# Decay attention in two passes, and a new order of work in the loops over quads of heads

**Profiler page.** The page is one execution under the profiler, slowest core; times in us unless marked ns, Lnnn a source line. Parts: engine busy times, 40 slices in busy tenths (PEclk is TensorE's granted clock), DMA queues, the critical chain, the costliest instruction groups (busy, mean ns, idle before and its releaser), DMA issues. The chain is left out here.

```text
span 2179.3 us, 29565 instructions
## 1 busy us (share of the span) xinstructions
PE 1633.6 (75%) x9342; PEld 1302.6 (60%) x9342; DVE 1108.1 (51%) x3249; ACT 745.5 (34%) x2049; POOL 331.4 (15%) x388
## 2 busy tenths in 40 slices
PE   2999848998688777707949898349999857877365
PEld 1887737776577455605738687338787745555233
DVE  4778462222665677521126544532323258886777
ACT  0233211111111788402213243331212136776343
POOL 4000024000530000140044100330000041200000
PEclk8999959999899999658989999569999969999788
DMA  6100027665210000026831000221222030000001
GB/s 209 61 0 0 0 52 254 205 212 164 63 44 0 2 2 2 23 87 188 250 102 49 1 1 23 112 80 66 118 78 103 25 107 11 21 1 1 1 0 39
DMA packets 73001, 150.12 MB, mean 69 GB/s; under 512 B 17600, under 2 KB 30656, under 8 KB 69824
## 3 DMA queue, kind: packets, MB, share of 16 engines
q1 hardware_dynamic: 53696, 101.62, 14.4%
q0 software_dynamic: 9984, 27.28, 3.9%
q10 hardware_dynamic: 9216, 19.93, 2.7%
HBM read 103.69 MB, written 42.99 MB: 67 GB/s over the span
## 5 line engine op out<-in xcount | busy, mean ns | idle before, releaser
L1889 ACT ACTIVATE a_pr<-a_pr,a_negmax 128x256 f32<-128x256 f32 x256 | 127.0, 499 | 44.8 <-DVE a_negmax L1944 41.5
L2577 PE MATMUL x_p_g<-x_xT,x_wf 128*128 128x320 f32 x512 | 141.1, 437 | 1.5 <-ACT x_xT L2606 1.5
L2589 PE MATMUL x_p_o<-x_wp,x_hT 128*128 128x256 f32 x640 | 140.3, 380 | 1.1 <-DVE x_hT L2643 1.1
L2589 PEld LDWEIGHTS x_p_o<-x_wp,x_hT 128*128 128x128 f32 x640 | 120.9, 190 | 19.1 <-DVE x_hT L2643 3.0
L123 PE MATMUL x_p_o<-x_w,x_hT 128*128 128x256 f32 x448 | 111.4, 391 | 20.7 <-DVE x_hT L954 13.7
L2618 ACT ACTIVATE x_r<-x_p_g 128x320 f32<-128x320 f32 x128 | 56.0, 437 | 200.7 <-PE x_p_g L2577 200.7
L2577 PEld LDWEIGHTS x_p_g<-x_xT,x_wf 128*128 128x128 f32 x512 | 98.3, 192 | 42.3 <-issue 3.3
L2643 DVE TENSOR_TENSOR x_hT<-x_r 128x320 f32<-128x320 f32 x128 | 63.0, 492 | 103.3 <-ACT x_r L2618 103.3
L2358 ACT ACTIVATE a_pr<-a_pr,a_negmax 128x128 f32<-128x128 f32 (+1 forms) x256 | 113.3, 447 | 6.3 <-DVE a_negmax L2456 3.1
L115 PE MATMUL x_p_g<-x_xT,x_w 128*128 128x256 f32 x448 | 109.5, 388 | 1.5 <-ACT x_xT L913 1.5
L123 PEld LDWEIGHTS x_p_o<-x_w,x_hT 128*128 128x128 f32 x448 | 80.4, 189 | 42.3 <-DVE x_hT L954 21.4
(11 more groups left out here) (475 smaller groups left out, 3730.4 us busy)
## 6 DMA issues: line engine op xcount, KB each, us to landing
x_w<-L_ffn_experts SPq DMA_DIRECT2D x32, 512.0 KB, 3.7
x_w<-L_ffn_experts SPq DMA_DIRECT2D x56, 256.0 KB, 2.7
slot_results<-x_y ACTq DMA_DIRECT2D x56, 256.0 KB, 2.3
x_xin<-slots SPq DMA_DIRECT2D x48, 256.0 KB, 2.9
slots<-a_zeros SPq DMA_DIRECT2D x8, 1024.0 KB, 11.0
x_wf<-L_ffn_c_fc SPq DMA_DIRECT2D x8, 1024.0 KB, 4.8
x_wp<-L_ffn_c_proj SPq DMA_DIRECT2D x8, 1024.0 KB, 6.9
x_w<-L_ffn_experts SPq DMA_DIRECT2D x24, 257.0 KB, 3.9
```

The costliest lines, as they stand in the source:

```text
L1889: a.activation(pr[n % 2][:, r, t, :], pr[n % 2][:, r, t, :], ACT.Exp, bias=negmax[n % 2][:, r, t:t + 1], accum_out=rsum[b % 2][:, t, h:h + 1])
L2577: last = pe.matmul(p_g[n % GB][:, 0:HALF], wf[p][:, c, f * P:(f + 1) * P], xT[p][:, c, half * HALF:(half + 1) * HALF], start=(c == 0), sto ...
L2589: last = pe.matmul(p_o[t % 2][:], hT[:, f, t * P:(t + 1) * P], wp[p][:, f, :], start=(f == 0), stop=(f == FC - 1))
```

**Timings so far.**

| | us |
|---|---|
| median of 3 runs | 2195.78 (2192.71 to 2196.62) |
| profiled execution | 2181.0, span 2179.3 |
| window 1840 to 1905 (decay loop): PE / DVE / ACT busy | 52.01 / 53.32 / 47.37 of 65 |
| window 815 to 870 (latent loop): PE / DVE / ACT busy | 41.05 / 39.50 / 45.31 of 55 |
| decay: one copy of a turned head, DVE / ACT | 0.686 / 0.593 |
| latent: one copy of a turned head, DVE / ACT | 0.553 / 0.482 |
| latent: eight scans of a quad with both negations, start to start of the last negation | 806.42 to 809.04 |
| latent: values, then scores of a quad, busy on PE | 0.86 and 0.94 |

**Task.**

```python
q = proj(Wq, bq)
k = proj(Wk, bk)
v = proj(Wv, bv)
attn_scores = jnp.einsum('bhqd,bhkd->bhqk', q, k) / jnp.sqrt(jnp.float32(D))
...
attn_scores = attn_scores * decay_mask[None]
attn_probs = jax.nn.softmax(attn_scores, axis=-1)
out = jnp.einsum('bhqk,bhkd->bhqd', attn_probs, v)
out = out.transpose(0, 2, 1, 3).reshape(B, S, H * D)
return jnp.einsum('bse,fe->bsf', out, Wo) + bo
```

**Modification.** In the decay layer all projections move into a first pass over the sequences, with queries, keys and values of all eight held in SBUF; the value tile is zeroed by GpSimd, and ScalarE instead of VectorE writes the values into it. The negation of the maxima moves to GpSimd. In the latent layer the negation goes away: the scan computes the negated score and its minimum, and the exponential has scale -1. In both loops the scores run two quads ahead and stand behind the values of the present quad, VectorE scans quad n+1 ahead of its copies for quad n, and the two engines swap heads: ScalarE copies heads 0 and 1, VectorE heads 2 and 3.

```diff
 decay_attention
-        vz = [sb(f"vz{p}", [P, ST, H // 2, 2 * GROUP_ROWS]) for p in range(2)]
+        vz = sb("vz", [P, B, ST, H // 2, 3 * HD])
...
 gpsimd
                 gather(0)
                 gather(1)
-                normalise(0)
-                normalise(1)
-                for b in range(B):
-                    if b + 2 < B:
-                        normalise(b + 2)
+                g.memset(vz[:], 0.0).then_inc(zeroed, 1)
+                for b in range(B):
                     rstd_of(g, sh, mv, rstd, var, rst, b + 1)
                     if b + 2 < B:
                         g.wait_ge(added, b + 1)
...
+                def negate(n):
+                    for half in range(2):
+                        mine = slice(2 * half, 2 * half + 2)
+                        g.wait_ge(max_ready, 2 * n + half + 1)
+                        g.tensor_scalar(negmax[n % 2][:, mine, :], most[n % 2][:, mine, :], -1.0, None, ALU.mult
+                                        ).then_inc(neg_ready, 1)
...
+                for n in range(N):
+                    if n + 1 < N:
+                        negate(n + 1)
+                    if n % QUADS == 0 and n >= 1:
+                        widen(n // QUADS - 1)
...
 tensor
+                for b in range(B):
+                    e = b % 2
+                    pe.wait_ge(xn_ready, b + 1)
+                    turn(pe, p_in[e], xn, sh.ident[:]).then_inc(turned, 1)
+                    pe.wait_ge(xT_ready, b + 1)
...
                 def scores(n):
...
-                    if n >= 1:
-                        pe.wait_ge(neg_ready, 2 * n)
+                    else:
+                        pe.wait_ge(max_ready, 2 * n)
...
                 scores(0)
+                scores(1)
                 for n in range(N):
                     b, j = divmod(n, QUADS)
-                    if n + 1 < N:
-                        scores(n + 1)
-                    turn_probs(n, 0)
-                    turn_probs(n, 1)
...
-                    turn_probs(n, 2)
-                    turn_probs(n, 3)
...
-                    values(n)
+                    for r in range(R):
+                        turn_probs(n, r)
+                    values(n)
+                    if n + 2 < N:
+                        scores(n + 2)
+                    if b >= 1 and j == 0:
...
+                        turn_sums(b - 1)
+                    if b >= 1 and j == 2:
+                        output(b - 1)
...
 scalar
                     exps(n, 0)
                     exps(n, 1)
+                    for r in range(2):
+                        a.wait_ge(t_ps, n * R + r + 1)
+                        a.copy(prT[:, r, :], p_t[r % 2][:]).then_inc(t_ready_a, 1)
                     if j == 0 and b >= 1:
                         context(b - 1)
-                    if b + 1 < B and j < 3:
-                        (turned_rows, queries, keys)[j](b + 1)
-                    for r in (2, 3):
-                        a.wait_ge(t_ps, n * R + r + 1)
-                        a.copy(prT[:, r, :], p_t[r % 2][:]).then_inc(t_ready_a, 1)
...
 vector
+                for b in range(B):
+                    for k in range(K):
+                        combine(b, k)
+                    measure(b)
...
+                    normalise(b)
+                    if b >= 1:
+                        odd_queries(b - 1)
+                odd_queries(B - 1)
...
+                masked_max(0, 0)
+                masked_max(0, 1)
                 for n in range(N):
                     b, j = divmod(n, QUADS)
-                    masked_max(n, 0)
-                    masked_max(n, 1)
...
+                    if n + 1 < N:
+                        masked_max(n + 1, 0)
+                        masked_max(n + 1, 1)
+                    if b >= 1 and j == 0:
+                        reciprocals(b - 1)
+                    if b >= 1 and j == 1:
+                        divide(b - 1)
+                    if b >= 1 and j == 3:
                         add_out(b - 1)
...
-                    copy_turned(n, 0)
-                    copy_turned(n, 1)
...
+                    copy_turned(n, 2)
+                    copy_turned(n, 3)
 latent_attention (the same order in its loop, and)
-                            v.tensor_tensor_reduce(pr[n % 2][:, r, cols], p_s[r][:, cols], mask[:, cols], float(LAT) ** -0.5,
-                                                   NEG, ALU.add, ALU.max, accum_out=most[n % 2][:, r, t:t + 1])
-                    v.drain()
-                    v.tensor_scalar(negmax[n % 2][:, 2 * half:2 * half + 2, :], most[n % 2][:, 2 * half:2 * half + 2, :],
-                                    -1.0, None, ALU.mult).then_inc(neg_ready, 1)
+                            v.tensor_tensor_reduce(pr[n % 2][:, r, cols], p_s[r][:, cols], mask[:, cols], -float(LAT) ** -0.5,
+                                                   -NEG, ALU.add, ALU.min, accum_out=negmax[n % 2][:, r, t:t + 1])
+                    v.drain().then_inc(neg_ready, 1)
```

More of the change, by code:

```diff
@@ L1679, in decay_attention @@
         bqp, bvx, borow = sb("bqp", [P, 2, DC]), sb("bvx", [P, DC, P]), sb("borow", [P, D])
-        qe, qo, kT = ([sb(f"{n}{p}", [P, DC, S]) for p in range(2)] for n in ("qe", "qo", "kT"))
-        vz = [sb(f"vz{p}", [P, ST, H // 2, 2 * GROUP_ROWS]) for p in range(2)]
+        qe, qo, kT = (sb(n, [P, B, DC, S]) for n in ("qe", "qo", "kT"))
+        vz = sb("vz", [P, B, ST, H // 2, 3 * HD])
         pr = [sb(f"pr{p}", [P, R, ST, S]) for p in range(2)]
@@ L1685, in decay_attention @@
         rsum = [sb(f"rsum{p}", [P, ST, H]) for p in range(2)]
[L1686 to L1691, removed]
+        rden = sb("rden", [P, ST, H])
+        rwide = gathered[0][:, 0:ST, :].rearrange("p t (h d) -> p t h d", d=HD)
+        ctx_raw, cT = xn, xT
+        bank = [ctx.enter_context(nc.psum_tensor(f"{name}_bank{i}", [P, 512], F32)) for i in range(8)]
+        pair = lambda i: bank[i][:].rearrange("p (a s) -> p a s", a=2)
+        p_bo = bank[6][:, 0:D]
+        p_in, p_q, p_k, p_v = ([pair(4 * e + i) for e in range(2)] for i in range(4))
+        p_s, p_t, p_c, p_x = [pair(r) for r in range(R)], [bank[4], bank[5]], pair(6), pair(7)
         came = [sem(f"gathered{p}") for p in range(2)]
-        (consts, bo_ps, bo_ready, biased, added, var, rst, xn_ready, turned, xT_ready, q_ps, qe_ready, qo_ready, k_ps, k_ready,
-         v_ps, v_ready) = (sem(n) for n in (
-             "consts", "bo_ps", "bo_ready", "biased", "added", "var", "rst", "xn_ready", "turned", "xT_ready", "q_ps",
+        (consts, bo_ps, bo_ready, biased, zeroed, added, var, rst, xn_ready, turned, xT_ready, q_ps, qe_ready, qo_ready, k_ps,
+         k_ready, v_ps, v_ready) = (sem(n) for n in (
+             "consts", "bo_ps", "bo_ready", "biased", "zeroed", "added", "var", "rst", "xn_ready", "turned", "xT_ready", "q_ps",
              "qe_ready", "qo_ready", "k_ps", "k_ready", "v_ps", "v_ready"))
-        s_ps, neg_ready, exp_ready, t_ps, t_ready_v, t_ready_a, o_ps, ctx_read = (sem(n) for n in (
-            "s_ps", "neg_ready", "exp_ready", "t_ps", "t_ready_v", "t_ready_a", "o_ps", "ctx_read"))
+        s_ps, max_ready, neg_ready, exp_ready, t_ps, t_ready_v, t_ready_a, o_ps, ctx_read = (sem(n) for n in (
+            "s_ps", "max_ready", "neg_ready", "exp_ready", "t_ps", "t_ready_v", "t_ready_a", "o_ps", "ctx_read"))
         rden_ready, rwide_ready, r_ps, ctx_ready, out_ps, out_read, wmean_read = (sem(n) for n in (
@@ L1747, in _, with widen @@
+                def widen(b):
+                    g.wait_ge(rden_ready, b + 1)
+                    g.tensor_copy(rwide, rden[:].unsqueeze(3).broadcast_to([P, ST, H, HD])).then_inc(rwide_ready, 1)
+                negate(0)
+                for n in range(N):
[3 more added lines that the diff above has]
+                        widen(n // QUADS - 1)
+                widen(B - 1)
             @block.tensor
             def _(pe):
+                pe.wait_ge(consts, 1)
@@ new lines, in _ @@
+                for c in range(DC):
+                    last = pe.matmul(p_bo, bvx[:, c, :], Wo[:, c, :], start=(c == 0), stop=(c == DC - 1))
+                last.then_inc(bo_ps, 1)
+                for b in range(B):
[3 more added lines that the diff above has]
+                    pe.wait_ge(xT_ready, b + 1)
+                    if b >= 2:
+                        pe.wait_ge(qe_ready, b - 1)
+                        pe.wait_ge(qo_ready, b - 1)
+                    for c in range(DC):
+                        last = project(pe, p_q[e][:, c, :], Wq, xT, c * P)
+                    last.then_inc(q_ps, 1)
+                    if b >= 2:
+                        pe.wait_ge(k_ready, b - 1)
+                    if b == 1:
+                        pe.wait_ge(bo_ready, 1)
+                    for c in range(DC):
+                        last = project(pe, p_k[e][:, c, :], Wk, xT, c * P)
+                    last.then_inc(k_ps, 1)
+                    if b >= 2:
+                        pe.wait_ge(v_ready, b - 1)
```

(168 more changed lines are left out.)

52 lines of the change are left out of this document (9 added, 43 removed).

**Forecast.** The prediction took a circle of VectorE's scans and copies with TensorE's values and scores to bound both loops. Its terms, -40 + 47 + 11 = +18 us, rounded to +15, gave 2211 us, range 2186 to 2232.

**Outcome.** The kernel now needs 2.2% more time.

The changed kernel took 2244.86 us (median of 4 runs, 2237.02 to 2247.79) against 2196.2 us: a ratio of 1.0219, 95% interval 1.0191 to 1.0247. It is slower by 48.7 us, beyond the upper end of the forecast range of 2186 to 2232 us.

The account below looks back on a forecast made before the run.

Parts of the forecast that it names:

- The circle: Both loops: VectorE's scans and copies, then values and scores in series, set a quad at 6.9 us (decay), 5.8 to 5.9 (latent).
- The rival that it named: Both loops: ScalarE sets the pace, 5.8 us a quad (decay) and 5.1 (latent), about 2155 us; chance of faster 0.20.
- TensorE's durations inside the circle: Decay loop: values 1.0 us and most of the scores with handovers 1.15 us a quad, within a 6.9 us quad.
- the forecast was +11 us: Latent loop: a quad of about 5.8 to 5.9 us instead of 5.5, making the loop 11 us longer than before.
- The first pass: Decay layer, ahead of its loop: the first exponential moves from 1774.9 to about 1822 us, 47 later.
- seven steps of 7.2 us and 5 of zeroing: Decay layer's first pass: GpSimd needs 7.2 us a sequence, seven steps some 50 us, behind about 5 us of zeroing.
- What the loop gives back: Decay loop: ternary work falls into VectorE's idle time and the loop takes about 221 us, 40 less.
- Rounding: Whole kernel: the sum of +18 us was rounded down to +15, as the handovers were estimates.

**Why the forecast had the right direction and too small a size.**

**The main cause of the measured outcome.** There are two losses and one return. The decay layer's first pass takes 77.6 us instead of 31.0 up to the first exponential, and the loop gives back only 32 of these 46: with the pass moved alone the kernel took 2211.3 us, 15 more than before. On top of that the new order of work costs 33 us: 24 in the latent layer (2221.05 us with that layer put back, against 2244.86) and 10 in the decay layer (2221.05 against 2211.31). Its fault is one line: the scores of quad n+2 stand behind the values of quad n on TensorE, and the values behind VectorE's last copy, so VectorE waits for them, 72.3 and 68.3 us in the two loops. With the scores put ahead of the values, and nothing else changed, the kernel took 2147.45 us, 97 less.

**The circle: right.** The forecast said that VectorE would be bound in a circle of scans, copies, values and scores, longer than ScalarE's own work. Where TensorE ran the values and scores at the full clock, a quad without extra work took 6.73 us from scan to scan in the decay loop (from 1967.73 to 1974.46 us in the trace) and 5.5 in the latent one, and 7.4 and 6.2 where a division or an output sum came in between. The mean over the four quads of a sequence at the full clock is 7.1 and 5.9 us; the forecast had 6.9 and 5.8 to 5.9. The rival that it named, ScalarE setting the pace at 5.8 and 5.1 us a quad, came true only with the scores ahead of the values (5.7 and 4.9).

**The step that failed: TensorE's durations inside the circle.** The forecast took values (1.0 us) and most of the scores (1.15 with handovers) from the trace of before, where the granted clock was 0.97 in the middle of both loops. It kept them for an order in which TensorE waits 0.9 to 2.8 us for VectorE's copies in every quad of the decay loop. After the change the clock was 0.87 and 0.88 over the latent and the decay loop; a quad's scores took 1.97 us where it stood mostly at 1.2 GHz (mean 0.56) and 1.15 where it stood at 2.4 GHz. The size can be counted quad by quad in the profiled execution. Every quad with a granted clock of 1.00 took the shortest time of its kind: 6.73 us without extra work in the decay loop, 6.93 with reciprocals, 7.40 with a division or an output sum, and 5.5, 5.7 and 6.2 in the latent loop. In the decay loop 15 quads were longer than that, in the latent loop 17, each with a granted clock below 1.00, and together they were 17.8 and 16.1 us longer (about 0.5 us of this is a small operation on the ternary weights). Without this the decay loop would have taken 220.7 us, where the forecast had 221, and the latent loop 182.2, where it had about 187. So by this count the lower clock, which the forecast put at nothing, is the whole miss of 17.6 us in the decay loop and more than the miss of 11.8 us in the latent one, where the forecast was +11 us and the trace shows +22.8.

The Trainium skill, in "TensorE: Matmul & The Clock Gate", section "HAM oscillation — how this bites in real kernels", describes a loop whose waits for transfers throttle the clock again in every turn. This trace shows the like for TensorE's waits for VectorE, with 0.87 and 0.88 in place of 0.96 and 0.94, and with the scores ahead of the values, where most of these waits are gone, the clock was 0.98 and 0.97. But the price above is an estimate from one trace, as no run changed the clock and kept the order. Why the clock fell in some turns and not in others stays open.

**The first pass: right in size, with one term that was not named.** The forecast moved the first exponential by 47 us; the trace has 46.6. Its terms, seven steps of 7.2 us and 5 of zeroing, make 55, and it gave no reason for the 8 that it took off. The trace has 4.6 us more from the first gather to the first reciprocal root, 49.5 for the seven steps, and 7.5 less behind them: from the last reciprocal root to the first exponential it was 13.0 us, and in the kernel before 20.5 from the first root, where the granted clock was 0.66 instead of 1.00. So that the 47 came out is in part luck. GpSimd's 7.2 us a sequence was measured as 7.26 and the zeroing as 5.25. But taking GpSimd's bias additions out brought 1.4 us of the 6 to 8 expected, because without them TensorE set the pace, at 6.68 us a sequence.

**What the loop gives back: mis-sized.** The forecast was 40 us, and it measured 22.4. In the old order the moved pass gives back 32 (with the pass moved alone the loop took 229.0 us), and the new order takes 10 to 13 of these again. In the kernel with the latent layer put back, the quads of the 242.2 us loop lost 23.7 us below the full clock, counted as above, at 0.87 against 0.93 in the old order. So by this estimate it is the lower clock, and not the length of the circle, that makes the new order the longer one in the decay layer.

**Rounding.** The terms summed to +18 and were rounded down to +15; the stages of the profiled executions add up to +51.7. Of the 34 between, about 12 lie in the latent loop, 18 in the decay loop and 4 behind it, whose cause was not looked for (that last stage was 143.5 us before, 147.5 after, and 142.6 to 145.6 us in the other four kernels).

**What to carry to other kernels.**

In a queue that is worked off in order, an instruction whose inputs are long ready must not stand behind one that waits for the engine it feeds: here the scores behind the values closed a circle through two engines, and swapping two lines turned a loss of 49 us into a gain of 49. Working ahead by a further quad did not help as long as the issue order tied it to the present one. When a new order makes TensorE wait in every turn, take its durations at the lower clock for part of the turns: here about half of the quads were longer by it, by 1.1 us on average. And before moving a pass ahead of a loop, ask how much of its work the loop had hidden: 46 us went out ahead, and 32 came back.

**What the runs showed of the hardware.**

A small operation of VectorE was stretched while GpSimd wrote to SBUF. VectorE's timeline in the first pass of the kernel after:

```profile
1790.49 5.33 DVE L1945 TENSOR_SCALAR a_mv<-a_mv 128x2 f32<-128x2 f32 x1
...
1800.63 0.17 DVE L1945 TENSOR_SCALAR a_mv<-a_mv 128x2 f32<-128x2 f32 x1
...
1808.77 1.42 DVE L1945 TENSOR_SCALAR a_mv<-a_mv 128x2 f32<-128x2 f32 x1
```

The same operation, on two elements of each partition, took 0.17 us alone, 1.42 beside GpSimd's bias addition (1808.88 to 1810.15) and 5.33 beside its zeroing (1790.55 to 1795.80), and ended just behind them each time. The Trainium skill, in "SBUF — State Buffer", calls the port pair that these two engines share an exclusive lock, under "SBUF: two separate sides". This trace fits that, as the operation was held until GpSimd's ended; which port it used no run shows. The reciprocal root that waits for this operation started 0.1 us after it. With the bias additions out of the pass the operation took 0.17 us in seven of the eight sequences, and 5.31 in the one beside the zeroing.

The same code had two times. The latent layer's first pass, unchanged in all six kernels, brought the first exponential at 714.6 and 716.0 us in two profiled executions, with a granted clock of 1.00 between 650 and 700 us, and at 724.2 to 728.3 in four, with 0.80 to 0.83. Differences between kernels of less than about 15 us can be this, and not the change. The two kernels behind the 10 us of the decay layer's new order had 726.4 and 728.3 us there, so that difference is not this one.
